# Windowed attention and feed-forward: scores moved to the end of TensorE's step, the mask to the end of VectorE's

## The diff under test

On TensorE the call that computes the scores goes from behind the query and key projections to behind everything else of the step that is 128x128, just ahead of weights times values. On VectorE the mask with its two waits for the edge masks goes from ahead of x_lo, q_lo, key_lo and the values' copy to behind them. Nothing is added or taken out.

```diff
@@ TensorE, step @@
                 if full:
                     projections(st, True)
-                    scores(st)
                 else:
                     last_output_projection(kk)
                 if full and st.p in X_AT:
...
                 if in_first(i) and kk == G_AT:
                     make_g()
+                if full:
+                    scores(st)
                 if reached(behind.k, 0) and (full or kk < LAG):
                     weights_times_values(behind)
@@ VectorE, step @@
                 if full:
-                    if kk == 0:
-                        dve.wait_ge(edge_first, 16 * (i + 1))
-                    if kk == PAIRS:
-                        dve.wait_ge(edge_last, 16 * (i + 1))
-                    mask(st)
                     if st.p in X_AT:
                         x_lo(st.c + 1, 1 - st.cp, X_AT.index(st.p))
...
                         values_out(item_bank(m_), 2 * st.cp + what[0], what[1])
+                    if kk == 0:
+                        dve.wait_ge(edge_first, 16 * (i + 1))
+                    if kk == PAIRS:
+                        dve.wait_ge(edge_last, 16 * (i + 1))
+                    mask(st)
                     if in_first(i) and kk == 1:
```

## What the kernel has to compute

```python
def attn(x):                      # x is layernormed
    Q, K, V = heads(x @ Wq + bq), heads(x @ Wk + bk), heads(x @ Wv + bv)
    scores = einsum('bhid,bhjd->bhij', Q, K)
    columns = where(abs(j - i) <= 64, scores, 0.0)
    return merge(softmax(columns) @ V) @ Wo + bo
x = x + layernorm(attn(layernorm(x)))
x = x + layernorm(ffn(layernorm(x)))   # (silu(x Wg) * (x Wu)) Wd, width 768, weights int / 127
```

## The kernel as it stood

| what | value |
|---|---|
| time, median of 3 runs | 1053.92 us (1053.41 to 1055.31) |
| profiled execution, span | 1049.2 us |
| TensorE busy | 999.3 us (95%) |
| VectorE busy | 762.5 us (73%) |
| ScalarE busy | 612.1 us (58%) |
| GpSimd busy | 415.5 us (40%) |
| mask, VectorE L1007, 512 calls | 186.6 us, 420 ns each |
| exponentials, ScalarE L850, 512 calls | 252.3 us, 494 ns each, and 187 ns for each sum |

### One profiled run, no edit

How to read it: one execution, slowest core, us unless ns; L and a number is a source line. 1 busy time by engine, 2 the same in 40 slices (tenths; PEclk the granted TensorE clock), 3 DMA queues, 4 the chain that set the end, 5 groups by cost and what they waited for, 6 DMA issues and landing times. The chain is left out here.

```text
span 1049.2 us, 25441 instructions
## 1 busy us (share of the span) xinstructions
PE 999.3 (95%) x8093; PEld 824.6 (79%) x8093; DVE 762.5 (73%) x2957; ACT 612.1 (58%) x1915; POOL 415.5 (40%) x785
## 2 busy tenths in 40 slices
PE   5899999999999999999999999999999998899996
PEld 3477878787888788878787878788878887789895
DVE  5776686868686868686868685858585868688885
ACT  4365565655565656565656565656565757465653
POOL 3442343524253434343434342525343433153535
PEclk9999999999999999999999999999999999899999
DMA  9000000000000000000000000000000002010101
GB/s 330 16 2 3 2 3 1 3 2 6 1 3 1 6 2 3 1 6 2 3 1 6 2 3 1 5 2 3 1 5 2 2 2 91 1 40 20 40 20 41
DMA packets 15494, 17.88 MB, mean 17 GB/s; under 512 B 2905, under 2 KB 14322, under 8 KB 15346
## 3 DMA queue, kind: packets, MB, share of 16 engines
q1 hardware_dynamic: 14642, 13.91, 4.0%
q10 hardware_dynamic: 704, 2.17, 0.5%
HBM read 11.88 MB, written 4.19 MB: 15 GB/s over the span
## 5 line engine op out<-in xcount | busy, mean ns | idle before, releaser
L1182 POOL TENSOR_SCALAR s<-s,neg_em,inv 128x256 f32<-128x256 f32 x512 | 276.7, 555 | 0.1
L850 ACT ACTIVATE s<-s,neg_m 128x256 f32<-128x256 f32 x512 | 252.3, 494 | 0.0
L1177 POOL TENSOR_TENSOR r<-em,inv 128x4 f32<-128x4 f32 x128 | 25.8, 201 | 474.9 <-DVE inv L1024 474.9
L1007 DVE CUSTOM_DVE_ANT_0 s<-ps_s,masks 128x256 f32<-128x256 f32 x512 | 186.6, 420 | 23.0 <-issue 23.0
L1074 DVE COPY pt<-ps_row 128x512 f32<-128x512 f32 x128 | 87.4, 683 | 113.0 <-PE ps_row L601 112.7
L656 PE MATMUL ps_row<-pt,v 128*64 128x128 f32 (+1 forms) x1536 | 139.4, 316 | 7.9 <-ACT pt L877 7.4
L656 PEld LDWEIGHTS ps_row<-pt,v 128*64 128x64 f32 x1536 | 91.4, 136 | 58.3 <-issue 26.8
L893 ACT ACTIVATE em<-neg_m 128x4 f32<-128x4 f32 x128 | 26.3, 206 | 155.3 <-DVE neg_m L1012 154.1
L1077 DVE TENSOR_TENSOR ot_lo<-ps_row,ot_hi 128x256 fp32r<-128x256 f32 x128 | 53.6, 419 | 62.9 <-ACT ot_hi L871 62.5
L850 ACT ACTIVATION_READ_ACCUMULATOR s<-s,neg_m 128x1 f32 x512 | 95.5, 187 | 0.0
L601 PE MATMUL ps_pt<-ident,s 128*128 128x128 f32 x512 | 83.9, 286 | 9.9 <-issue 9.7
(11 more groups left out here) (258 smaller groups left out, 2535.0 us busy)
## 6 DMA issues: line engine op xcount, KB each, us to landing
x_res<-in_x SPq DMA_DIRECT2D x8, 512.0 KB, 10.2
out<-f_y SPq DMA_DIRECT2D x16, 256.0 KB, 2.1
raw_k<-in_wk ACTq DMA_DIRECT2D x1, 1024.0 KB, 7.3
raw_v<-in_wv SPq DMA_DIRECT2D x1, 1024.0 KB, 10.0
raw_q<-in_wq ACTq DMA_DIRECT2D x1, 1024.0 KB, 11.2
raw_o<-in_wo SPq DMA_DIRECT2D x1, 1024.0 KB, 10.6
f_int_gate<-in_w_gate SPq DMA_DIRECT2D x1, 768.0 KB, 4.9
f_int_up<-in_w_up SPq DMA_DIRECT2D x1, 768.0 KB, 6.7
```

The costliest lines, as they stand in the source:

```text
L850: last = nc.scalar.activation(s[:, slot, u, :], s[:, slot, u, :], ACT.Exp, bias=neg_m[:, slot, u:u + 1], accum_out=total[:, slot, u:u + 1])
L1007: nc.vector.tensor_tensor_reduce(out=s[:, slot, u, :], in0=ps_s[h][:, tile * WIN:(tile + 1) * WIN], in1=masks[:, 2 * st.cp + tile, :], sca ...
L1182: last = nc.gpsimd.tensor_scalar(s[:, slot, u, :], s[:, slot, u, :], neg_em[:, slot, u:u + 1], inv[:, slot, u:u + 1], ALU.add, ALU.mult)
```

## Measured

Slower: a run takes 9.9% more time than it did.

The changed kernel takes 1157.72 us (median of 4 runs, 1154.15 to 1159.33) against 1053.81 us for the kernel before: ratio 1.0986, 95% interval [1.0963, 1.1009]. It is 104 us slower.

The account below looks back on a forecast made before the run. A VectorE and ScalarE loop was to bound the kernel: 6.8 us mean, plus 0.2 for copies and 0.25 for the output projection, makes 7.3 against TensorE's 6.5; 0.8 x 128 = 100 us more, about 1155 us, range 1120 to 1195.

Parts of the forecast that it names:

- The predicted cause: VectorE and ScalarE: mask behind key_lo, key_hi and the previous exponentials closes a loop, 6.8 us mean, against about 5.2 before.
- 7.3 us a step: Attention loop: forecast step length from loop, extra ScalarE copies and output projection, against TensorE's 6.5 us.
- The loop: VectorE and ScalarE, mask to next mask: 6.5 us, or 7.15 with the values' copy in four of eight steps.
- The part from mask to the end of key_hi: First stretch of the VectorE and ScalarE loop, read from the earlier trace as 5.6 us.
- Four more ScalarE copies: ScalarE: four more copies in eight steps, each about the size of key_hi, add 0.2 us a step.
- The output projection: TensorE: 50 matmuls of 0.12 us ahead of the projections, plus waiting for pt; 2 us in eight steps, 0.25 a step.
- TensorE's saving: TensorE: scores next to weights times values save one tile-shape change, 0.1 us a step, 13 us over 128 steps.
- if TensorE stayed the limit: Rival: ScalarE's part overlaps, the loop is shorter, only the saved 13 us show, 1041 us; faster given 0.05.

## Looking back

### Why the prediction was right, and in which steps it was wrong

**The main cause.** The predicted cause is the measured one: VectorE's new order closes a loop across VectorE and ScalarE, which makes the kernel 104 us slower. After the change the mask of a step stands behind key_lo, key_lo needs key_hi, ScalarE writes key_hi behind the exponentials of the step before, and those need the mask before. In the changed kernel this loop takes 6.18 us in a plain step and 6.77 us with the values' copy, where steps 3, 5 and 6 took 5.18 before. With VectorE's new order alone and the scores in their old place, the kernel took 1160.31 us (ratio 1.1041), about as long as with both halves, 1157.72 us. With the mask put ahead of the values' copy only, the steps with values away from step 0 fell from 6.77 to 6.18 us and the time to 1137.33 us. With both halves of the change but ScalarE's exponentials moved behind q_hi and key_hi, which cuts the loop, five of eight steps fell to 5.06 to 5.96 us and the time to 1129.80 us, while the step with the output projection grew from 10.60 to 13.02 us and the one at the loop end from 9.03 to 10.46.

The loop's mean, (4 x 6.18 + 4 x 6.77) / 8 = 6.48 us, is no longer than the mean step of the kernel before, 103.6 / 16 = 6.48 us, which has the output projection in it. The loop costs time because it is the least length of each short step. TensorE was busy 585.91 of 600 us before, so 101.2 of 103.6 us in 16 steps; without two output projections of 7.3 us each (538.88 to 546.16 us below) this is about 5.4 us a step, an estimate. Before, TensorE ran on with next to no idle time, 14 of 600 us; the other engines passed most short steps in 5.18 us and waited for it in the step with the output projection, 12.45 us long. After, TensorE waited for pt, the transposed weights, in 67 of 83 steps, 56.9 of the 71 us that it stood idle, and the output projection comes on top of steps that the loop has already stretched.

**The total.** Forecast were 1155 us and 7.3 us a step; measured were 1157.72 us and 116.2 / 16 = 7.26 us. The agreement to 3 us is luck, as four errors cancelled:

- The loop, forecast 6.5 us plain and 7.15 us with values, took 6.18 and 6.77 us, 0.3 less in the mean. The part from mask to the end of key_hi was read from the trace before as 5.6 us; it took 509.97 - 504.62 = 5.35 us. The missing 0.25 us was neg_m, VectorE's small instruction between the mask and the exponentials, which took 0.42 us where the forecast read it and 0.17 us after the change, told below.
- Four more ScalarE copies, forecast as 0.2 us a step: steps 0, 1 and 2 of a chunk's eight were longer than the loop alone by 0.33, 0.32 and 0.25 us, which is 0.11 us a step; the fourth, y, falls into the next term.
- The output projection, forecast to stretch its step by 2 us, stretched it by 10.60 - 6.18 = 4.4 us, 0.55 us a step. This was the largest mis-sized term.
- The end of the loop body was not in the sum at all: 9.03 - 7.10 = 1.9 us in 16 steps, 0.12 us a step. The kernel before pays it too, 7.57 - 5.29 = 2.3 us.

The measured terms add up: 6.48 + 0.11 + 0.55 + 0.12 = 7.26 us.

The timeline of the changed kernel at the output projection shows where those 4.4 us come from:

```profile
538.88 0.38 PE L704 MATMUL ps_misc<-wo_hi,ot_hi 128*128 128x256 f32 x1
...
541.60 0.20 ACT L894 ACTIVATE em<-neg_m 128x4 f32<-128x4 f32 x1 [3.13 <-DVE neg_m L1013]
...
545.54 0.69 PE L706 MATMUL ps_misc<-g,rt 17*128 x2
...
546.34 0.58 ACT L867 COPY y<-ps_misc 128x512 f32<-128x512 f32 x1 [2.56 <-PE ps_misc L706]
...
548.72 0.48 ACT L842 ACTIVATE q_hi<-ps_proj,bias_col 128x256 fp32r<-128x256 f32 x1 [1.02 <-PE ps_proj L560]
```

ScalarE waits 2.56 us for the projection's result, copies it (0.5 us), and waits 1.02 us more for the query and key projections behind it: 4.1 us, nearly all of the stretch. The projection ran from 538.88 to 546.16 us, where the next transposes start, 7.3 us and not 50 x 0.12 = 6 us, above all since each of its two matmuls with g is two instructions and holds TensorE for about 0.6 us. Even so this step is shorter than before, 10.60 against 12.45 us: TensorE no longer lags behind the others and begins the projection 2.7 us ahead of em, the first exponentials of the step before, where before it began 0.2 us ahead of it (480.46 against 480.67 us), and so hides more of it. That gives back 1.85 us a chunk, while every other kind of step got longer.

**TensorE's saving.** The prediction priced one change of tile shape fewer at 0.1 us a step, 13 us in all, and gave it as what would show if TensorE stayed the limit. It did not show. The timeline of TensorE in the changed kernel:

```profile
519.77 0.28 PE L621 MATMUL ps_s<-key_hi,q_lo 64*128 64x256 f32 x2
519.98 1.09 PE L656 MATMUL ps_row<-pt,v 128*64 128x256 f32 x12
```

From the last pair of scores, which needs 0.12 us, to weights times values 0.21 us pass, so 0.09 us is spent between these two shapes as well. The Trainium skill, TensorEngine Tiling (Array Packing), Key Properties, says that changing the tiling mode drains TensorE. The trace agrees in that a gap of 0.09 us stands between these two shapes. What remains is one change of shape fewer out of four, on an engine that now waits 71 us of 600. With TensorE's half alone the kernel took 1096.36 us, 44.6 us more than the kernel before (1051.75 us in that round), so moving the scores has a cost of its own: the mask comes after the later scores, key_lo behind it holds a PSUM bank, and TensorE waited 23.6 us of 600 for key_lo. The prediction saw no such price. In the changed kernel, where q_lo and key_lo come ahead of the mask, the trace has no wait of TensorE for key_lo, and the place of the scores makes little difference there, 1157.72 us late and 1160.31 us early. So the two halves, +44.6 and +108.6 us alone, make +104 together and not 153.

### What to carry to other kernels

When an instruction moves on an engine that works in program order, write down for each neighbour it now stands behind what that one waits for, and follow the waits until you come back to the moved instruction one step earlier. The sum of the durations around that ring is the least length of a step. Price it for each kind of step, and compare it with the busiest engine's own work in the same kind of step, not with its mean over all steps: here the ring's mean was the mean step of before, 6.48 us, and it still cost 104 us. A step that another engine already bounds neither pays for the ring nor is paid back: taking 0.6 us out of the ring in four steps of eight brought 20 us and not 38.

### What the hardware showed that was not expected

**A small VectorE instruction beside GpSimd.** In the kernel before, neg_m, 128x4 elements, took 0.17 us alone and mostly 0.41 to 0.45 us beside GpSimd's scaling. Two places, GpSimd's row and VectorE's; the second is inside the stretch from which the prediction read its loop:

```profile
255.73 1.28 POOL L1194 TENSOR_TENSOR x_res<-x_res,y 128x512 f32 x1
...
255.79 1.24 DVE L1012 TENSOR_SCALAR neg_m<-m 128x4 f32<-128x4 f32 x1
...
524.56 2.16 POOL L1182 TENSOR_SCALAR s<-s,neg_em,inv 128x256 f32<-128x256 f32 x4
...
525.79 0.42 DVE L1012 TENSOR_SCALAR neg_m<-m 128x4 f32<-128x4 f32 x1
```

Between 200 and 700 us of that kernel, 62 of 77 neg_m overlapped GpSimd work: 51 took 0.41 to 0.45 us, three that began at the start of GpSimd's residual addition took 1.22 to 1.24, and eight 0.17 to 0.22. The other 15 took 0.17. In the first place neg_m ends at 257.03 us, 0.02 us after the addition at 257.01. In the second the four scalings of the row take 0.54 us each, the third ends near 524.56 + 3 x 0.54 = 526.18, and neg_m ends at 526.21. The short ones began less than 0.2 us ahead of the end of the GpSimd instruction beside them. After the change the scaling is over when neg_m starts (503.05 + 2.16 = 505.21 against 506.12), and neg_m took 0.17 us; six that began in the last 0.01 to 0.16 us of the residual addition took 0.17 to 0.19. The Trainium skill, SBUF — State Buffer, Who interferes with whom, says that a tensor_scalar in a two-port mode and a GpSimd instruction exclude each other for the whole instruction. The trace agrees in these rows: neg_m took as long as was left of the GpSimd instruction that it began beside, where that was more than its own 0.17 us. In which mode neg_m ran the trace does not show.

**The end of a loop body.** Every pass of the loop cost idle time that waits on nothing shown. In the changed kernel:

```profile
513.08 0.65 PE L601 MATMUL ps_pt<-ident,s 128*128 128x128 f32 x4 [2.64 <-issue]
...
514.71 0.63 PE L560 MATMUL ps_proj<-xnt_lo,wq_hi 128*128 128x256 f32 x2
...
516.53 0.37 ACT L872 CAST ot_hi<-ps_row 128x256 fp32r<-128x256 f32 x1 [1.27 <-issue]
```

TensorE stood 2.64 us, and ScalarE 1.27 us, which lies in the ring. The windows around TensorE's restart, with the granted clock third from the end:

```profile
510.00:513.00 3.00, 0.44 (x9) 0.20 (x4) 2.97 (x14) 0.00 (x0) 1.97 (x4) 1.00 0.02 5
513.00:517.00 4.00, 3.92 (x21) 3.93 (x22) 1.26 (x4) 2.64 (x11) 0.00 (x0) 0.59 0.08 18
```

Behind the pause the clock fell for some 4 us to a mean of 0.59 of 2.4 GHz, most of that stretch at 1.2 GHz, and a pair of 128x256 matmuls took 0.43 us instead of 0.24. Over 150 to 750 us the mean clock was 0.96 against 1.00 before. It fell in twelve stretches: five behind the loop ends, six behind waits of 2.24 us for pt (one ended at 466.22 us) and one behind a wait of 1.83 us. At the loop ends of the kernel before TensorE paused for 1.46 to 1.88 us, and the clock stayed at 1.00. What the lower clock cost is open in part. The six steps in which it fell behind a wait for pt took 6.49 or 6.50 us, as long as the same kind of step at full clock. In the step with the output projection and at the loop end it may have a share, and no run here takes it away by itself. Among the four runs of the changed kernel the one with the highest mean clock, 0.973, was also the shortest, 1154.15 us, against 1157.28 to 1159.33 us at 0.96.
